# Linear attention on smaller tensor-engine tiles, in steps of 256 tokens

### Which function is being tuned?

```python
qkv = query @ in_proj_weight.T + in_proj_bias        # L = 8 (attended axis), 256 batches, 256 wide
q, k, v = jnp.split(qkv, 3, axis=-1)                  # 16 heads of 16
q = relu(to_heads(q)); k = relu(to_heads(k)); v = to_heads(v)
q_ = concatenate([q * sin_t, q * cos_t]); k_ = concatenate([k * sin_t, k * cos_t])
kv = einsum('bshd,bshm->bhmd', k_, v)
z = 1.0 / maximum(einsum('blhd,bhd->blh', q_, k_.sum(axis=1)), EPS)
attn = einsum('blhd,bhmd,blh->blhm', q_, kv, z)
return attn @ out_w.T + out_b
```

### What does the change do?

Scores are formed only within 64 tokens: tiles of 32 rows x 64 columns, eight at once. The products with v and ones use tiles of 64 rows x 32 columns, eight at once. A step covers 256 tokens, that is four sub-blocks of 64 (h, u), so that masks, maximum, reciprocal, copies and products handle 512 columns. The products' tile takes two banks and is single now; so are `den`, `rec` and `num`. Tokens are ordered in groups of 8 entries instead of 16. Queries and keys of the next iteration are both made in an iteration's first step, values and the output in its second; the residual sum is moved one step on.

```diff
-GRP = 16
-NG = SGP // GRP
+GRP = 8
@@ stage_attention
+        SUB = P // 2
+        NV = SGT // P
+        NG = SGT // (2 * P)
-        sm = [[sb(f"sm{i}_{j}", [P, C, 2, P]) for j in range(NJ)] for i in range(2)]
-        den = [sb(f"den{i}", [P, C, P]) for i in range(2)]
+        sm = [[sb(f"sm{i}_{j}", [P, 2, C, 2, SUB]) for j in range(NJ)] for i in range(2)]
+        den = sb("den", [P, 2, 2, C, SUB])
...
-        ps_s = [ps(f"ps_s{j}", [P, C, 2, P]) for j in range(NJ)]
-        ps_o = [ps(f"ps_o{i}", [P, 2, C, P]) for i in range(2)]
+        ps_s = [ps(f"ps_s{j}", [P, 2, C, 2, SUB]) for j in range(NJ)]
+        ps_o = ps("ps_o", [P, 2, 2, 2, C, SUB])
+        def of_subs(half, n, u):
+            it, g = divmod(n, NG)
+            return half[it % 2][:, :, g * 2 * P:(g + 1) * 2 * P].rearrange("p c (h u t) -> p u h c t", h=2, u=2)[:, u]
@@ gpsimd (scalar's at_hi likewise)
-                pool.tensor_tensor(at_lo[it % 2][:, :, cols], an[n % 2][:, :, :], at_hi[it % 2][:, :, cols].bitcast(F32),
-                                   ALU.subtract).then_inc(alo_ok, 1)
+                for u in range(2):
+                    ins = pool.tensor_tensor(of_subs(at_lo, n, u), an[n % 2][:, u, :, :, :],
+                                             of_subs(at_hi, n, u).bitcast(F32), ALU.subtract)
+                ins.then_inc(alo_ok, 1)
@@ scalar: queries and keys in one step
                 if g == 0 and it + 1 < SG:
                     queries(it + 1)
-                if g == 1 and it + 1 < SG:
                     keys(it + 1)
@@ vector
-                dve.reciprocal(rec[n % 2][:, :, :], den[n % 2][:, :, :]).then_inc(rec_ok, 1)
+                dve.reciprocal(rec[:, :, :, :, :], den[:, :, :, :, :]).then_inc(rec_ok, 1)
...
-                if g == 2 and it >= 1:
-                    residual(it - 1)
-                if g == 3 and it + 1 < SG:
+                if g == 0 and it >= 2:
+                    residual(it - 2)
+                if g == NG - 1 and it + 1 < SG:
                     values(it + 1)
             denominators(N - 1)
+            residual(SG - 2)
             residual(SG - 1)
@@ tensor: queries
                     if it == 0:
                         pe.wait_ge(w_lo_ok, C)
+                    elif it < 3:
+                        pe.wait_ge(v_ok, (it - 1) * NV + NV - 1 + e)
                     else:
-                        pe.wait_ge(v_ok, (it - 1) * NG + 3 + e)
+                        pe.wait_ge(x2_ok, (it - 3) * C + e + 1)
@@ tensor: scores
-                        mm = pe.matmul(ps_s[j][:, e, :, :], kk[it % 2][rows, e, tok], qq[it % 2][rows, e, :, tok],
-                                       start=True, stop=True, tile_position=(j * ROWS, 0))
+                            for u in range(2):
+                                at = ((2 * g + h) * 2 + u) * SUB
+                                tok = slice(at, at + SUB)
+                                mm = pe.matmul(ps_s[j][u * SUB:(u + 1) * SUB, h, e, :, :], kk[it % 2][rows, e, tok],
+                                               qq[it % 2][rows, e, :, tok], start=True, stop=True,
+                                               tile_position=(j * ROWS, u * SUB))
@@ tensor: attend
-                            pe.matmul(ps_o[n % 2][rows, 0, e, :], v_pad[it % 2][:, g, e * NJ + j, o, :],
-                                      sm[n % 2][j][:, e, o, :], start=(e == 0 and o == 0), stop=(o == 1),
-                                      skip_group_check=True, tile_position=(0, j * ROWS))
+                                    pe.matmul(ps_o[rows, u, h, 0, e, :], v_pad[it % 2][keys_u, 2 * g + h, e * NJ + j, o, :],
+                                              sm[n % 2][j][keys_u, h, e, o, :], start=(h == 0 and e == 0 and o == 0),
+                                              stop=(o == 1), skip_group_check=True, tile_position=(u * SUB, j * ROWS))
...
-                        mm = pe.matmul(ps_o[n % 2][rows, 1, :, :], ones[:, o, :], sm[n % 2][j][:, :, o, :], start=False,
-                                       stop=(o == 1), skip_group_check=True, tile_position=(0, j * ROWS))
+                                mm = pe.matmul(ps_o[rows, u, h, 1, :, :], ones[keys_u, o, :], sm[n % 2][j][keys_u, h, :, o, :],
+                                               start=False, stop=(o == 1), skip_group_check=True,
+                                               tile_position=(u * SUB, j * ROWS))
@@ tensor: main loop
                 if it + 1 < SG:
                     if g == 0:
                         queries(it + 1)
-                    if g == 1:
                         keys(it + 1)
-                if g == 2 and it >= 1:
+                    if g == NG - 1:
+                        values(it + 1)
+                if g == NG - 1 and it >= 1:
                     output(it - 1)
-                if g == 3 and it + 1 < SG:
-                    values(it + 1)
```

More of the change, by code:

```diff
@@ L59 @@
 NB = T // BLK
-C_ID, C_MASK, C_PAR = 0, P, 2 * P
+C_ID, C_MASK, C_PAR = 0, P, P + GRP * B
 C_PAD = C_PAR + 2
@@ L508, in stage_attention @@
         kk = [sb(f"kk{i}", [P, C, SGT]) for i in range(2)]
-        v_pad = [sb(f"v_pad{i}", [P, NG, HP, 2, ROWS]) for i in range(2)]
+        v_pad = [sb(f"v_pad{i}", [P, NV, HP, 2, ROWS]) for i in range(2)]
         ones = sb("ones", [P, 2, ROWS])
-        sm = [[sb(f"sm{i}_{j}", [P, C, 2, P]) for j in range(NJ)] for i in range(2)]
-        den = [sb(f"den{i}", [P, C, P]) for i in range(2)]
-        rec = [sb(f"rec{i}", [P, C, P]) for i in range(2)]
-        num = [sb(f"num{i}", [P, C, P]) for i in range(2)]
-        an = [sb(f"an{i}", [P, C, P]) for i in range(2)]
+        sm = [[sb(f"sm{i}_{j}", [P, 2, C, 2, SUB]) for j in range(NJ)] for i in range(2)]
+        den = sb("den", [P, 2, 2, C, SUB])
+        rec = sb("rec", [P, 2, 2, C, SUB])
+        num = sb("num", [P, 2, 2, C, SUB])
+        an = [sb(f"an{i}", [P, 2, 2, C, SUB]) for i in range(2)]
         at_hi = [sb(f"at_hi{i}", [P, C, SGT], F32R) for i in range(2)]
@@ L551, in by_batch, with of_chunk @@
         def by_batch(ap):
-            return ap.rearrange("p (g b s) -> p b g s", g=NG, b=B)
+            return ap.rearrange("p (g b s) -> p b g s", b=B, s=GRP)
+        def of_subs(half, n, u):
+            it, g = divmod(n, NG)
+            return half[it % 2][:, :, g * 2 * P:(g + 1) * 2 * P].rearrange("p c (h u t) -> p u h c t", h=2, u=2)[:, u]
         def tokens(half, it, c):
             return half[:, c, it * SGT:(it + 1) * SGT]
-        def of_group(half, it, g, c):
-            return half[:, c, it * SGT + g * P:it * SGT + (g + 1) * P]
+        def of_chunk(half, it, i, c):
+            return half[:, c, it * SGT + i * P:it * SGT + (i + 1) * P]
         def weight_piece(i):
@@ L579, in late_of @@
         def late_of(n):
-            if 0 <= n < PW + SW:
-                return n
-            return n - 4 if PW + SW + 4 <= n < LATE + 4 else None
+            first = range(2 * n, min(2 * n + 2, PW + SW))
+            return first if n < 4 else range(PW + SW + 2 * (n - 4), min(PW + SW + 2 * (n - 3), LATE))
         @block.sync
@@ L608, in _ @@
             for n in range(N):
-                it, g = divmod(n, NG)
-                cols = slice(g * P, (g + 1) * P)
                 pool.wait_ge(num_ok, n + 1)
@@ L614, in _ @@
                     pool.wait_ge(ahi_ok, n - 1)
-                pool.tensor_tensor(an[n % 2][:, :, :], num[n % 2][:, :, :], rec[n % 2][:, :, :], ALU.mult
+                pool.tensor_tensor(an[n % 2][:, :, :, :, :], num[:, :, :, :, :], rec[:, :, :, :, :], ALU.mult
                                    ).then_inc(an_ok, 1)
                 pool.wait_ge(ahi_ok, n + 1)
-                pool.tensor_tensor(at_lo[it % 2][:, :, cols], an[n % 2][:, :, :], at_hi[it % 2][:, :, cols].bitcast(F32),
-                                   ALU.subtract).then_inc(alo_ok, 1)
-                if late_of(n) is not None:
-                    late_tails(late_of(n))
+                for u in range(2):
+                    ins = pool.tensor_tensor(of_subs(at_lo, n, u), an[n % 2][:, u, :, :, :],
+                                             of_subs(at_hi, n, u).bitcast(F32), ALU.subtract)
+                ins.then_inc(alo_ok, 1)
+                for i in late_of(n):
+                    late_tails(i)
         @block.scalar
@@ L642, in numerators @@
                 act.wait_ge(den_ok, n + 1)
-                if n >= 2:
-                    act.wait_ge(an_ok, n - 1)
-                act.activation(num[n % 2][:, :, :], ps_o[n % 2][:, 0, :, :], ACT.Copy).then_inc(num_ok, 1)
+                if n >= 1:
+                    act.wait_ge(an_ok, n)
+                act.activation(num[:, :, :, :, :].rearrange("p u h c t -> p (u h) (c t)"),
+                               ps_o[:, :, :, 0, :, :].rearrange("p u h c t -> p (u h) (c t)"), ACT.Copy).then_inc(num_ok, 1)
             def attended_heads(n):
@@ L651, in attended_heads @@
                     act.wait_ge(op_ok, (it - 1) * C)
```

(93 more changed lines are left out.)

### Where does the old version spend its time?

One profiled execution on the slowest core, in us unless ns is written; L12 is line 12 of the kernel. 1 busy time (PEld: TensorE's weight loads), 2 busy tenths in 40 slices (PEclk: granted clock), 3 DMA queues, 4 the chain that ended last, 5 costly groups with the idle time before them and its releaser, 6 DMA issues. The chain is left out here.

```text
span 1098.9 us, 23734 instructions
## 1 busy us (share of the span) xinstructions
PE 1006.9 (92%) x8390; PEld 952.5 (87%) x8390; DVE 715.8 (65%) x1312; ACT 580.9 (53%) x1156; POOL 409.0 (37%) x468
## 2 busy tenths in 40 slices
PE   5999999999999998989798995999999999999993
PEld 5999999999999998666576884999988988888893
DVE  5757475656666575788756332897766776776672
ACT  5646454545555464423144332876666666676661
POOL 0061000000000000133322730677877777778775
PEclk9999999999999999999988998999999999999996
DMA  7678151524263330110000422857666666776652
GB/s 247 215 212 312 55 203 60 183 71 170 87 221 115 116 115 23 49 49 21 21 1 25 159 91 84 315 155 220 217 215 204 193 191 190 220 219 215 193 144 34
DMA packets 56914, 160.22 MB, mean 146 GB/s; under 512 B 14385, under 2 KB 32434, under 8 KB 56722
## 3 DMA queue, kind: packets, MB, share of 16 engines
q1 hardware_dynamic: 43938, 137.04, 34.7%
q0 software_dynamic: 12912, 22.25, 10.0%
HBM read 136.38 MB, written 20.80 MB: 143 GB/s over the span
## 5 line engine op out<-in xcount | busy, mean ns | idle before, releaser
L1543 ACT ACTIVATE e_w_hi<-e_w_raw 128x512 fp32r<-128x512 f32 x243 | 143.2, 624 | 46.1 <-DMA e_w_raw<-in_ffn_w 46.1
L615 POOL TENSOR_TENSOR b_an<-b_num,b_rec 128x256 f32<-128x256 f32 x16 | 11.7, 728 | 417.2 <-DVE b_rec L713 374.7
L1495 POOL TENSOR_TENSOR e_w_lo<-e_w_raw,e_w_hi 128x512 fp32r<-128x512 f32 x81 | 105.6, 1304 | 83.4 <-DVE e_w_lo L1585 48.7
L368 DVE TENSOR_TENSOR a_w_lo<-a_w_raw,a_w_hi 128x512 fp32r<-128x512 f32 x204 | 128.4, 685 | 1.9 <-ACT a_w_hi L287 1.9
L381 DVE SCALAR_TENSOR_TENSOR a_hid<-a_ps_u,a_w_col,a_g_act 128x512 f32<-128x512 f32 x96 | 72.1, 751 | 80.0 <-ACT a_g_act L303 80.0
L441 PE MATMUL a_ps_g<-a_x_hi,a_w_hi 128*128 128x256 f32 x384 | 109.8, 286 | 13.8 <-DVE a_x_lo L373 10.7
L1674 PE MATMUL e_ps_o<-e_w_hi,e_h_hi 128*128 128x256 f32 x324 | 96.2, 297 | 26.5 <-DVE e_h_lo L1614 25.8
L1585 DVE TENSOR_TENSOR e_w_lo<-e_w_raw,e_w_hi 128x512 fp32r<-128x512 f32 x162 | 115.0, 750 | 4.1 <-ACT e_w_hi L1543 4.1
L287 ACT ACTIVATE a_w_hi<-a_w_raw 128x512 fp32r<-128x512 f32 x204 | 112.6, 616 | 3.5 <-DMA a_w_raw<-in_cond_w 3.5
L303 ACT ACTIVATE a_g_act<-a_ps_g 128x512 f32<-128x512 f32 x96 | 57.3, 597 | 108.1 <-PE a_ps_u L443 108.1
L384 DVE TENSOR_TENSOR a_h_lo<-a_hid,a_h_hi 128x512 fp32r<-128x512 f32 x96 | 66.5, 693 | 70.6 <-ACT a_h_hi L308 70.6
(11 more groups left out here) (214 smaller groups left out, 3269.0 us busy)
## 6 DMA issues: line engine op xcount, KB each, us to landing
e_w_raw<-in_ffn_w SPq DMA_DIRECT2D x81, 770.0 KB, 6.5
a_w_raw<-in_cond_w SPq DMA_DIRECT2D x68, 768.0 KB, 4.4
x_slots<-a_slots POOLq DMA_DIRECT2D x27, 258.0 KB, 5.4
e_x_raw<-x_slots SPq DMA_DIRECT2D x27, 258.0 KB, 2.7
e_b<-in_be POOLq DMA_DIRECT2D x27, 128.0 KB, 5.4
a_x_raw<-in_xT SPq DMA_DIRECT2D x8, 256.0 KB, 4.6
b_x_raw<-in_xT SPq DMA_DIRECT2D x8, 256.0 KB, 3.9
d_x_raw<-x SPq DMA_DIRECT2D x8, 256.0 KB, 2.6
```

The costliest lines, as they stand in the source:

```text
L368: dve.tensor_tensor(w_lo[:, slot, cols], w_raw[raw][:, cols], w_hi[:, slot, cols].bitcast(F32), ALU.subtract).then_inc(w_lo_ok, 1)
L1495: pool.tensor_tensor(w_lo[:, slot, cols], w_raw[slot][:, cols], w_hi[:, slot, cols].bitcast(F32), ALU.subtract)
L1543: act.activation(w_hi[:, slot, cols], w_raw[slot][:, cols], ACT.Copy).then_inc(w_hi_ok, 1)
```

### How long did it take before?

| | us |
|---|---|
| median of 3 runs (1099.9 to 1102.91) | 1101.49 |
| the profiled execution, time / span | 1100.44 / 1098.9 |
| PE busy over the span | 1006.9 (92%) |
| DVE busy | 715.8 (65%) |
| ACT busy | 580.9 (53%) |
| POOL busy | 409.0 (37%) |

### Did it help?

New time over old: 1.0075, so slower.

The kernel became slower: 1108.85 us (median of 4 runs, 1107.36 to 1112.39) after 1100.8 us (4 runs), a ratio of 1.0075 with a 95% interval of 1.0047 to 1.0103.

What follows compares the result with a forecast made beforehand. The tensor engine, working in order, was taken as the limit where the change acts. From 1101.5 us, less 16 us of gain in small products, plus 12 us of waits, it forecast 1097.5 us, range 1085 to 1118.

Steps and rivals of the forecast that it cites:

- 16 us of gain in the small products: Tensor engine's attention steps: twice the tiles at once, half the columns per product; about two thirds of 23 us taken.
- 12 us of new waits: Waits of the tensor engine: 5 us for value copies, 5 for the residual, 1 or 2 for the low half.
- The one way to slower that was spelt out: Small products: records start no faster than 28 ns, 62 us instead of 47, about 1124 us; slower by over 0.3%: 0.38.
- The 0.7 us of gaps: Tensor engine, each 128-token step of 2.95 us: two gaps where the tile shape changes, about 0.7 us together.
- Value copies: Tensor engine waits 3 times, 5.6 us, for copies behind the reciprocal; each grows about 1.8 us, together 5 us.
- residual sum: Projection of the last queries waits for a residual behind a long reciprocal on the vector engine: 5 us more, once.
- the low half: At the end, the 4.4 us wait about doubles, while fewer masks give some back: 1 or 2 us more.

### Why was the prediction wrong?

The main cause: TensorE runs its program in order, and the longer steps put long work of other engines ahead of what it needs next. With the tiles, the steps and the number of instructions left as the change made them, and only three pieces of other engines' work moved (value copies and residual sum ahead of the reciprocal on VectorE, the late weights one step later on ScalarE and GpSimd), the kernel took 1095.58 us instead of 1108.85 us, 13.3 us less, and was faster than the 1100.3 us before. That is more than the 8 us that the change lost. In the stage it is 13.5 us: the waits for other engines fell by 11.7 us (22.0 to 10.3) and the projections by 3.5 us, while TensorE's pauses inside the small products (below) stayed. The prediction had these waits in its sum; what it lacked is what made the change slower in spite of them.

- **Forecast and sum.** The prediction was 1097.5 us: 16 us of gain in the small products less 12 us of new waits. It was 1108.85 us, slower where faster was forecast as likelier. The one way to slower that was spelt out, that records can't start faster than 28 ns apart, did not happen: the products with v start 9.5 ns apart (1.21 us for 128 records).
- **The gain of the tiles was there.** Without a pause the small products of 256 tokens take 3.55 us, those of 128 tokens took 3.02 us: 48.3 us became 28.4 us, 20 us less where 16 were put into the sum. (The 0.7 us of gaps that the prediction reads off the small products' rows can't be seen in those rows; the weight loads of the step before the change show them, 0.33 and 0.41 us. The forecast's sum doesn't use them.)
- **The waits were the right ones, and their total was right partly by luck.** Value copies 7.5 us instead of 5.6, residual sum 4.7 instead of none, the low half of the result, which GpSimd makes for the output projections, 8.9 instead of 4.4: 11.1 us more, forecast 12. But the copies grew by 1.9 us where 5 were forecast, and the low half by 4.5 us where 1 or 2 were; the residual sum was right (4.7 for 5). The reciprocal of 512 columns takes 3.35 us and stands ahead of the copies and the residual sum.
- **The step that failed: the sum of gain and waits held nothing for what follows from a faster stream and from longer waits.** With the gain and the waits as measured, -20 and +11.1 us, the kernel would have been faster. Two terms were missing: pauses, 10.7 us, and projections at the lower clock, some 7 us.
- **First missing term: pauses for instructions, 10.7 us.** TensorE stood still in the middle of small products, up to 2.0 us at a time, in different places of the step; six of the eight steps' products had such a pause. The change added 1024 records, and with each a weight load, 2048 instructions in all; the page of the profile shows 57 instruction packets instead of 49 (0.93 MB instead of 0.80). That is 16 KB and 256 instructions a packet. In the steps with a pause such packets came 3.3 to 4.0 us apart (for example at 457.5 and 461.5, 469.0 and 472.5, 480.3 and 484.1, 514.9 and 518.3), and each of these four pauses began about 1 us after one and ended 2.3 to 2.9 us after it; a step's products use up two packets in 3.55 us. With half of these products left out, the pauses vanished (0.4 us left, elsewhere), the packets fell from 57 to 50, and the kernel took 1102.67 us. The Trainium skill, "Runtime: NRT & Kernel Launch", section "Instruction fetch mechanics", says that the instruction memory is refilled in 16 KiB blocks of 256 instructions and that crossing a block is mostly hidden. The trace agrees on the block, and differs on what is hidden for streams as dense as these: 10.7 us showed. That TensorE waits for the packets is read from these times and from the halved products; no run changed the number of instructions without the number of products.
- **The pauses are not the main cause.** Leaving the half of the products out gave 6.2 us (10.0 us in the stage), of which some 4 us are shorter products; the waits for the other engines grew by 5.5 us at the same time. Without the long waits the same edit gave 6.0 us (1095.58 to 1089.59). Pauses of 11.5 us stayed in the kernel that was 13.3 us faster.
- **Second missing term: the clock.** Behind waits and pauses projections ran at the lower of the two clocks, 1.2 GHz: the 512-column products started 0.42 us apart instead of 0.23. The granted clock was 0.83 to 0.91 in four stretches of 20 us that had 1.00 before. Over the stage it was 0.88 after 0.97, and the same 240 records of projections kept TensorE busy for 59.5 us after 52.5 us. In the stage's sum, +8.6 us = -20 (tiles) + 10.7 (pauses) + 11.1 (waits) and some 7 us left over, which these 7.1 us of longer projections fill; no run changed the clock by itself. With the work moved it came back in part: 1.00 from 456 to 516 us, 0.73 in the 30 us behind, 0.90 over the stage, and 56.1 us of projections.
- **A hidden third wait.** ScalarE stood 7.5 us for the transfer of late weights. The change had put their use 128 tokens earlier, and the transfer started 8 us later (493.26 instead of 485.11 us). It didn't show among TensorE's waits, since the other waits held TensorE up for longer: the stand ended at 497.98 us, before the small products of that step (499.50). With value copies and residual sum moved alone, it came out as a wait of 9.1 us, and the kernel took 1101.13 us; with the late weights moved as well, 1095.58 us. The prediction didn't look at this edit.
- **Not settled.** Putting projections between the small products, with copies and residual sum first, gave 1098.97 us, 2.2 us less than without, and left 9.1 us of pauses, 5.7 us of them in the last two steps, which have nothing to put between. Together with the later weights it was not tried.

### What carries over to other kernels?

When operations are merged into larger ones, list for each in-order engine what now stands behind the longer operation and who waits for it; short work that another engine needs next goes ahead of a long reciprocal. After taking one wait away, look for a second that lay behind it. And count instructions per microsecond when a product is cut into smaller tiles: a stream that is twice as dense may pause for its instructions.

### What did the runs show of the hardware?

- Products in 64 x 32 tiles, eight at once, started 9.5 ns apart (128 records in 1.21 us), against 28 ns in 128 x 32 tiles, four at once.
- Bursts of small products that take 512 TensorE instructions a step, 3.55 us without a pause, paused 0.5 to 2.0 us at a time in six of eight steps; with 256 instructions in 3.00 us there was no pause inside them. In the bursts with a pause, instruction packets of 256 came 3.3 to 4.0 us apart.
- The reciprocal took 6.5 ns a column at 512 columns (3.353 us) and 6.8 at 256 (1.753 us), so merging two saved little, where the masked products (0.68 us for 512 columns either way) halved in number.
